# Channel halves of a state-space scan exchanged in the decay input of odd chunks instead of in the sums, with a new order of stages in each tile

### What does this kernel compute?

```python
def _ssm(u, Wdbc, Wdt, bdt, Alog, Dp):
    dbc = jnp.einsum('bse,re->bsr', u, Wdbc)
    dlt, Bm, Cm = jnp.split(dbc, [R, R + N], axis=-1)
    delta = jax.nn.softplus(jnp.einsum('bsr,er->bse', dlt, Wdt) + bdt)
    A = -jnp.exp(Alog)
    dA = jnp.exp(delta[..., None] * A)
    dBu = delta[..., None] * Bm[:, :, None, :] * u[..., None]

    def step(h, xs):
        dA_t, dBu_t, C_t = xs
        h = dA_t * h + dBu_t
        y = jnp.einsum('ben,bn->be', h, C_t)
        return (h, y)
    ...
    return ys.swapaxes(0, 1) + u * Dp
...
z1 = _ssm(z1, Wdbc1, Wdt1, bdt1, Alog1, Dp1)
y1 = act_mx * z1
...
y2 = act_mx * z2
out = jnp.einsum('bse,de->bsd', y1 + y2, Wf) + bf + skip
```

### What does the change do?

The input terms of odd chunks are now formed with the two halves of 64 channels crossed (`of = (g + c) % 2`), and their decays are made from `delta_x`, a crossed copy of `delta` that ScalarE makes once in each slot (`exchange`); the host lays out `alog` to match (`crossed`). In the sums each bank now takes the even or the odd chunk of a quad (`n = 2 * i + h`), so that both banks end with the channels in place. `swap_sums` and `swap` go, and VectorE adds the second bank from PSUM (`add_others`). The stages of a slot get new places: on TensorE the z product is whole at chunk 1, the output product moves from chunk 6 to 4, the step-size product from 7 to 5, and the sums are spread anew; on VectorE `step_size` stands between the two scans of chunk 1, `scaled_input` moves from chunk 3 to 2, the second addition from 5 to 4 and the output's drain from 7 to 6; on ScalarE the softplus is made for the slot after the next, and its other stages move. The renaming of one tile and one semaphore is left out of the diff.

```diff
...
@@ -1898,7 +1898,7 @@
                     if m == 7 and r + 1 < 2 * B:
                         build(r + 1, 2 * q)
                         build(r + 1, 2 * q + 1)
-                    if q == 3 and slot >= 1 and where(slot - 1)[1] == 1:
+                    if q == 2 and slot >= 1 and where(slot - 1)[1] == 1:
                         gating(slot - 1)
                     if q == 1 and b >= 1 and slot % 16 in (5, 9, 13):
                         output(b - 1, slot % 16 // 4 - 1)
@@ -1954,14 +1954,13 @@
                     act.activation(du_t[slot % 2][:, :, :].rearrange("p k n -> p (k n)"), s_bank, ACT.Copy
                                    ).then_inc(du_t_ready, 1)
 
-                def swap_sums(slot):
-
-                    act.wait_ge(summed, 16 * (slot + 1))
-                    if slot >= 1:
-                        act.wait_ge(y_added, slot)
+                def exchange(slot):
+
+                    act.wait_ge(decay_ready, 16 * slot + 2)
                     for g in range(2):
-                        act.activation(swap[g * 64:(g + 1) * 64, :], acc[1][(1 - g) * 64:(2 - g) * 64, :], ACT.Copy
-                                       ).then_inc(swapped, 1)
+                        act.activation(delta_x[g * 64:(g + 1) * 64, :], delta[slot % 2][(1 - g) * 64:(2 - g) * 64, :],
+                                       ACT.Copy).then_inc(exchanged, 1)
+                    act.wait_ge(exchanged, 2 * (slot + 1))
 
                 def half_output(piece):
                     act.wait_ge(o_full, 2 * piece + 1)
@@ -1973,33 +1972,38 @@
                 softplus_end(0)
                 direct(0)
                 turned_du(0)
-                for chunk in range(CHUNKS + 8):
+                softplus(1)
+                softplus_end(1)
+                for chunk in range(CHUNKS + AHEAD):
+                    if chunk >= AHEAD:
+                        slot, c = (chunk - AHEAD) // 8, (chunk - AHEAD) % 8
+                        b, s, m = where(slot)
+                        if c == 5 and slot + 1 < SLOTS:
+                            turned_du(slot + 1)
+                        if c == 5 and b >= 1 and slot % 2 == 0:
+                            half_output((b - 1) * 2 * TT + slot % 16 // 2)
+                        if c == 7 and slot + 2 < SLOTS:
+                            softplus(slot + 2)
+                            softplus_end(slot + 2)
                     if chunk < CHUNKS:
                         slot = chunk // 8
                         b, s, m = where(slot)
                         if chunk % 8 == 0:
                             act.wait_ge(delta_ready, slot + 1)
+                        if chunk % 8 == 1:
+                            exchange(slot)
+                        of = delta_x if chunk % 2 else delta[slot % 2]
                         for i in range(2):
                             step = chunk * 2 + i
                             n = step % N
                             if step >= DECAYS:
                                 act.wait_ge(scanned, step - DECAYS + 1)
-                            act.activation(decay[step % DECAYS][:, :], delta[slot % 2][:, :], ACT.Exp,
+                            act.activation(decay[step % DECAYS][:, :], of[:, :], ACT.Exp,
                                            scale=neg_a[:, s, m, n:n + 1]).then_inc(decay_ready, 1)
-                    if chunk < AHEAD:
-                        continue
-                    slot, c = (chunk - AHEAD) // 8, (chunk - AHEAD) % 8
-                    b, s, m = where(slot)
-                    if c == 0 and slot + 1 < SLOTS:
-                        softplus(slot + 1)
-                        softplus_end(slot + 1)
-                    if c == 3 and slot >= 1:
-                        swap_sums(slot - 1)
-                    if c == 4 and slot + 1 < SLOTS:
-                        direct(slot + 1)
-                        turned_du(slot + 1)
-                    if c == 7 and b >= 1 and slot % 2 == 0 and slot < SLOTS:
-                        half_output((b - 1) * 2 * TT + slot % 16 // 2)
+                    if chunk >= AHEAD:
+                        slot, c = (chunk - AHEAD) // 8, (chunk - AHEAD) % 8
+                        if c == 2 and slot + 1 < SLOTS:
+                            direct(slot + 1)
 
             @block.tensor
             def _(pe):
@@ -2059,7 +2063,8 @@
                             to = dbu[chunk % 2][:, i * 512:(i + 1) * 512].rearrange("p (j k n) -> p k j n", k=4, n=2)
                             for g in range(2):
                                 cols_to = slice(g * 64, (g + 1) * 64)
-                                last = pe.matmul(to[cols_to, k, :, :], du_t[slot % 2][rows, k, cols_to],
+                                of = (g + c) % 2
+                                last = pe.matmul(to[cols_to, k, :, :], du_t[slot % 2][rows, k, of * 64:(of + 1) * 64],
                                                  diag[rows, c, k, :, :], start=True, stop=True)
                                 if k == 3:
                                     last.then_inc(dbu_full, 1)
@@ -2070,10 +2075,9 @@
                     if h == 0:
                         pe.wait_ge(weighted, quad + 1)
                         if q == 0 and slot >= 1:
-                            pe.wait_ge(acc_drained, slot)
-                            pe.wait_ge(swapped, 2 * slot)
+                            pe.wait_ge(y_added, slot)
                     for i in range(2):
-                        n = 2 * h + i
+                        n = 2 * i + h
                         for g in range(2):
                             to = (g + i) % 2
                             ins = pe.matmul(acc[i][to * 64:(to + 1) * 64, :], half[g * 64:(g + 1) * 64, :],
@@ -2103,24 +2107,27 @@
                         continue
                     slot, c = chunk // 8, chunk % 8
                     b, s, m = where(slot)
-                    if c <= 3 and slot >= 1:
-                        sums(4 * slot - 2 + c // 2, c % 2)
+                    if c in (0, 2) and slot >= 1:
+                        sums(4 * slot - 2, c // 2)
+                    if c == 3 and slot >= 1:
+                        sums(4 * slot - 1, 0)
+                        sums(4 * slot - 1, 1)
                     if slot == SLOTS:
                         continue
-                    if c in (0, 2) and slot + 1 < SLOTS:
-                        z_product(slot + 1, range(c, c + 2))
+                    if c == 1 and slot + 1 < SLOTS:
+                        z_product(slot + 1, range(DT))
                     if c == 4 and slot + 1 < SLOTS:
                         turn(slot + 1)
-                    if c == 5:
-                        sums(4 * slot, 0)
-                        sums(4 * slot, 1)
-                    if c >= 6:
-                        sums(4 * slot + 1, c - 6)
-                    if c == 6 and b >= 1:
+                    if c == 4 and b >= 1:
                         pe.wait_ge(z_direct, min(slot + 2, SLOTS))
                         output(b - 1, slot % 16 // 2, range(slot % 2 * 4, slot % 2 * 4 + 4))
-                    if c == 7 and slot + 2 < SLOTS:
+                    if c == 5 and slot + 2 < SLOTS:
                         dt_product(slot + 2)
+                    if c in (5, 6):
+                        sums(4 * slot, c - 5)
+                    if c == 7:
+                        sums(4 * slot + 1, 0)
+                        sums(4 * slot + 1, 1)
                 for piece in range(2 * TT):
                     pe.wait_ge(o_drained, (B - 1) * 2 * TT + piece)
                     output(B - 1, piece, range(ET))
@@ -2166,13 +2173,12 @@
                     dve.wait_ge(z_direct, slot + 1)
                     dve.tensor_tensor(y, acc[0], y, ALU.add).then_inc(acc_drained, 1)
 
-                def add_swapped(slot):
+                def add_others(slot):
 
                     b, s, m = where(slot)
                     y = y_sum[b % 2][:, m, :]
-                    dve.wait_ge(swapped, 2 * (slot + 1))
                     dve.wait_ge(acc_drained, slot + 1)
-                    dve.tensor_tensor(y, swap[:, :], y, ALU.add).then_inc(y_added, 1)
+                    dve.tensor_tensor(y, acc[1], y, ALU.add).then_inc(y_added, 1)
 
                 def output(b, piece):
                     t, h = piece // 2, slice(piece % 2 * 256, (piece % 2 + 1) * 256)
@@ -2209,19 +2215,19 @@
                     slot, c = chunk // 8, chunk % 8
                     b, s, m = where(slot)
                     scan(chunk, 0)
+                    if c == 1 and slot + 1 < SLOTS:
+                        step_size(slot + 1)
                     if c == 4 and slot >= 1:
                         add_sums(slot - 1)
                     scan(chunk, 1)
-                    if c == 1 and slot + 1 < SLOTS:
-                        step_size(slot + 1)
-                    if c == 3 and slot + 1 < SLOTS:
+                    if c == 4 and slot >= 1:
+                        add_others(slot - 1)
```

(20 more changed lines are left out.)

### What does the profiler show before the change?

The page is one execution under the profiler, slowest core; times in us unless marked ns, Lnnn a source line. Parts: engine busy times, 40 slices in busy tenths (PEclk is TensorE's granted clock), DMA queues, the critical chain, the costliest instruction groups (busy, mean ns, idle before and its releaser), DMA issues. The chain is left out here.

```text
span 6068.1 us, 136615 instructions
## 1 busy us (share of the span) xinstructions
PE 5548.3 (91%) x58510; PEld 3145.8 (52%) x58510; DVE 4367.1 (72%) x5872; ACT 2989.3 (49%) x4999; POOL 2960.3 (49%) x955
## 2 busy tenths in 40 slices
PE   8899979997989899859989899999999999999998
PEld 3455545553555555434445555555555555555555
DVE  1455545552655555546559999999999999999996
ACT  0122212221555555531256666666666666666664
POOL 0000000000000000014359989999898998989997
PEclk9999989998999999979999999999999999999999
DMA  6200020001000000014331111111111111201111
GB/s 222 70 31 31 23 74 32 31 23 63 10 17 17 17 17 17 8 58 156 129 110 49 61 39 48 51 58 65 49 50 39 56 65 49 68 25 54 63 47 31
DMA packets 145197, 321.73 MB, mean 53 GB/s; under 512 B 25946, under 2 KB 27227, under 8 KB 134379
## 3 DMA queue, kind: packets, MB, share of 16 engines
q1 hardware_dynamic: 142322, 309.20, 14.8%
q10 hardware_dynamic: 2304, 4.20, 0.2%
HBM read 238.46 MB, written 74.89 MB: 52 GB/s over the span
## 5 line engine op out<-in xcount | busy, mean ns | idle before, releaser
L1896 POOL TENSOR_TENSOR sc_state<-sc_state,sc_c_rows 128x2048 f32<-128x2048 f32 x512 | 2374.2, 4642 | 288.6 <-DVE sc_state L2203 275.4
L2203 DVE TENSOR_TENSOR_SCAN sc_state<-sc_decay,wide 128x512 f32<-128x512 f32 x2048 | 2346.7, 1200 | 101.7 <-PE wide L2062 97.3
L1987 ACT ACTIVATE sc_decay<-sc_delta,sc_neg_a 128x512 f32<-128x512 f32 x2048 | 1455.6, 720 | 817.4 <-DVE sc_state L2203 804.7
L2062 PEld LDWEIGHTS wide<-sc_diag,sc_du_t 64*64 64x64 f32 x32768 | 972.6, 133 | 692.2 <-issue 455.8
L2062 PE MATMUL wide<-sc_diag,sc_du_t 64*64 64x128 f32 x32768 | 1173.4, 273 | 140.3 <-DVE sc_state L2203 140.3
L2079 PE MATMUL wide<-sc_state,sc_half 64*64 64x512 f32 x8192 | 1077.3, 592 | 10.4 <-POOL sc_state L1896 10.4
L1377 DVE CUSTOM_DVE_ANT_0 l_prob<-wide,l_mask_add 128x512 f32<-128x512 f32 x512 | 340.0, 683 | 285.9 <-PE wide L1247 285.7
L2036 PE MATMUL wide<-sc_xn_t,sc_w_z 128*128 128x512 f32 x1024 | 509.9, 621 | 2.5 <-DMA sc_xn_t<-xn_d 2.5
L1162 ACT ACTIVATE l_prob<-l_prob,l_s_max 128x512 f32<-128x512 f32 x512 | 366.0, 716 | 229.3 <-DVE l_s_max L1377 228.9
L509 PE MATMUL wide<-l_w,l_xn_t 128*128 128x512 f32 x1024 | 445.1, 592 | 1.7 <-PEq L84 1.7
L1258 PE MATMUL wide<-l_ident,l_prob 128*128 128x128 f32 x2048 | 293.9, 281 | 65.7 <-DVE l_prob_t L1386 38.6
(11 more groups left out here) (202 smaller groups left out, 6547.7 us busy)
## 6 DMA issues: line engine op xcount, KB each, us to landing
sc_c_rows<-c_d SPq DMA_DIRECT2D x64, 1024.0 KB, 4.8
sc_w_z<-wz_tiles SPq DMA_DIRECT2D x128, 256.0 KB, 2.7
x<-l_out SPq DMA_DIRECT2D x24, 1024.0 KB, 4.2
l_x<-x SPq DMA_DIRECT2D x16, 1024.0 KB, 6.4
mx_d<-fr_mx SPq DMA_DIRECT2D x16, 1024.0 KB
sc_mx<-mx_d SPq DMA_DIRECT2D x64, 256.0 KB, 2.7
pro_w_mod<-in_mod_w SPq DMA_DIRECT2D x6, 2048.0 KB, 11.3
l_w<-in_att_w SPq DMA_DIRECT2D x12, 1024.0 KB, 12.5
```

Of the source, the lines that this page charges most:

```text
L1896: pool.tensor_tensor(state[quad % STATES][:, :, :], state[quad % STATES][:, :, :], c_rows[(r * 4 + q) % ROWS][:, :, :], ALU.mult).then_inc ...
L1987: act.activation(decay[step % DECAYS][:, :], delta[slot % 2][:, :], ACT.Exp, scale=neg_a[:, s, m, n:n + 1]).then_inc(decay_ready, 1)
L2062: last = pe.matmul(to[cols_to, k, :, :], du_t[slot % 2][rows, k, cols_to], diag[rows, c, k, :, :], start=True, stop=True)
L2203: dve.tensor_tensor_scan(state[quad % STATES][:, step % 4, order], decay[step % DECAYS][:, order], pair[:, i, order], 0.0, ALU.mult, ALU.a ...
```

### How fast was the old version?

| quantity | value |
|---|---|
| median of three runs | 6061.12 us |
| the profiled execution's own time | 6069.96 us |
| its span | 6068.1 us |
| granted TensorE clock, mean over the span | 0.977 |
| busy over the whole span: TensorE, VectorE, ScalarE, GpSimd | 91%, 72%, 49%, 49% |
| granted clock from 4000 to 5000 us | 0.99 |

### What was predicted before the run?

TensorE and VectorE share the scan stage's bound; after the change TensorE is the longer. Winning 0.83 us a slot of its 1.01 us wait for scans, 106 us over 128 slots, gives 5955 us, between 5925 and 6010.

### Faster or slower?

The edit saved 2.9% of the run time.

The changed kernel takes 5884.6 us where the kernel before takes 6055.93 us beside it: a ratio of 0.9711, with an interval of 0.9677 to 0.9744. A second set of runs gave 5879.34 us against 6071.55 us: 0.968, 0.9664 to 0.9696. One execution of the first set took 11394.83 us, with TensorE's matmuls at up to twice their usual duration from start to end, and the ratio leaves it out.

What follows compares the result with a forecast made beforehand.

Steps and rivals of the forecast that it cites:

- The step that failed: TensorE in the scan stage: its work stays as it is, so at most its scan waits, 129 us, can be won: 5932 us.
- The wait for scans: TensorE in the scan stage: of 1.01 us a slot waiting for scans, 0.83 us is won, 106 us over 128 slots.
- The second addition: VectorE, scan stage: reading PSUM, it takes 0.67 us instead of 1.32 us, so VectorE falls to 21.15 us a slot.
- The softplus wait: VectorE, scan stage: its 0.34 us a slot wait for the softplus should go, since that is made a slot earlier.
- The way to the slower side: Chunk 1: VectorE stands 1.57 us for the 3.97 us z product; 23.53 us a slot, about 6137 us; slower: chance 0.06.

### Why the forecast had the direction right and the size wrong

The forecast was 5955 us, between 5925 and 6010; the kernel takes 5884.6 us, below that range. The gain, forecast at 106 us, is 171 us (192 us in the second set of runs).

The main cause of the measured outcome is that TensorE, which with VectorE bounds the scan stage of 128 slots, lost 0.77 us a slot of busy time and 1.0 us a slot of waiting for scans: busy 21.91 to 21.14 us, waits 1.02 to 0.01 us, in slots that went from 23.01 to 21.41 us. (The two add up to a little more than 1.60 us, since TensorE now waits 0.24 us a slot for GpSimd, 0.08 us before.) This needed both halves of the change. With the exchange of halves alone, which lets the second addition read PSUM, the kernel took 6055.6 us against 6071.55 us before, with the new order of stages alone 5973.28 us, with both 5879.34 us.

- **The step that failed** was that the change "leaves TensorE's work as it is", so that its wait for scans was all that could be won: at most 129 us, 5932 us. The forecast took the busy share for work that no order can shorten. The matmuls are the same, but busy time holds the cost of going between products on 64 x 64 tiles and products on the whole array. The old order made four such visits to the whole array in a slot, the new one makes two. Cutting the z product in two in the changed kernel, by products that add up scanned states, and so adding one visit, raised TensorE's busy time by 0.34 us a slot and the time by 39.6 us, against the same kernel with those products in front of an uncut z product. Two visits are then 0.68 us a slot and some 79 us, an estimate from that one pair of runs; 0.77 us x 128 = 99 us is the whole fall in busy time, of which at most 0.07 us a slot is the granted clock. The Trainium skill, page "TensorEngine Tiling (Array Packing)", section "Key Properties", says that a change of tiling mode drains TensorE. The traces agree in that each way there and back adds busy time, 0.34 us of it.
- **The wait for scans** of TensorE, 1.01 us a slot, was counted as won to 0.83 us. All of it went. The step held and was a little short.
- **The second addition** on VectorE was priced right, 1.32 to 0.67 us, but as shorter work. It was a stall: with two operands in SBUF the addition stood still while GpSimd multiplied, for up to 9.51 us in the run with the new order alone, and the scan behind it, and then TensorE, stood with it. Behind such stalls TensorE's granted clock fell to 1.2 GHz, for 17 us between 3400 and 5700 us of the kernel before, which the forecast didn't have either. In the old order taking the stall away won 16 us, because VectorE's wait for input terms rose from 0.82 to 1.45 us a slot; in the new order it won 94 us.
- **The softplus wait** of VectorE, 0.34 us a slot, went, as said: the step size waits for nothing.
- **The way to the slower side** was that VectorE would stand 1.57 us a slot for the z product, now in one block at chunk 1. That was the right place to look. It stands 0.19 us a slot there. But the margin is thin: the products that add up scanned states, 0.86 us of TensorE's work, moved from the chunk before to stand ahead of the z product made that wait 0.60 us, brought 0.62 us of TensorE's waits for scans back, and cost 69.9 us.

What stays open is how the 98 us of the new order alone divide between fewer visits and better places. Its trace shows 0.55 us a slot less busy time of TensorE and 0.45 us less waiting for scans than before, but the two can't be held apart cleanly: input terms behind a wait took 1.10 us where others took 0.87 us, and 1.98 us where the clock had fallen. The old order with fewer visits, and the old place of the softplus in the new order, weren't tried.

### What carries over to other kernels?

An engine's busy time is not a floor: before taking the busy share for work, compare the same group of matmuls behind different neighbours in the chain of waits, and let products on the whole array stand together where others run on 64 x 64 tiles. An addition of two SBUF tensors on VectorE, beside a GpSimd that is nearly always busy, is a stall of unknown length; look at its longest time beside its mean, and give it one operand in PSUM if there is one. Where two engines wait for each other, a saving on one of them shows only once the order lets it through: 16 us in one order, 94 us in the other, for the same edit.

### What did the runs show of the hardware that was not expected?

- One way from 64 x 64 tiles to the whole array and back costs TensorE 0.34 us by its busy time in a slot, 0.35 us by the chain of waits and 0.31 us by the kernel's time (0.37 us by the ratios). All but the second are from one pair of runs.
- A single product on a 64 x 64 tile between whole-array products held TensorE for 1.00 us, two for 1.01 us (z product cut in four), and four for 1.02 us (cut in two): one product is as dear as four.
- The lock between VectorE and GpSimd is no small tax. A 0.67 us addition took 9.51 us behind three multiplications in a row, while scans and additions with an operand in PSUM ran beside them unhindered.
- A stall on VectorE can cost TensorE twice. After 8.25 us without work the granted clock was 0.85 in the next 10 us, and the input terms of one chunk took 1.98 us instead of 1.06 us.
